# Last batch of an attention layer: one more half-group summed on GpSimd, second parts of splits by short-axis sums, roundings in pairs, and the merge's epsilon on VectorE

**Profile.** One profiled execution on the slowest core, in us unless ns is written; L12 is line 12 of the kernel. 1 busy time (PEld: TensorE's weight loads), 2 busy tenths in 40 slices (PEclk: granted clock), 3 DMA queues, 4 the chain that ended last, 5 costly groups with the idle time before them and its releaser, 6 DMA issues.

```text
span 1899.1 us, 26596 instructions
## 1 busy us (share of the span) xinstructions
PE 1850.7 (97%) x9314; PEld 1234.7 (65%) x9314; DVE 1449.6 (76%) x2510; ACT 1071.6 (56%) x1895; POOL 1079.7 (57%) x429
## 2 busy tenths in 40 slices
PE   7999997999999999999999999999999999999997
PEld 6888885455555555555555544777888888888886
DVE  6455765788888788888888866767797888888976
ACT  4222223566666666666666675656655755655654
POOL 1000003799999999989989885774333433333332
PEclk9999999999999999999999999999999999999999
DMA  7658549323344444433334213993011110210110
GB/s 271 229 213 244 210 159 220 79 63 66 65 83 90 90 90 84 90 72 67 66 72 90 101 60 109 321 332 107 23 45 47 43 44 22 67 44 22 45 45 24
DMA packets 120693, 200.08 MB, mean 105 GB/s; under 512 B 11126, under 2 KB 43894, under 8 KB 120054
## 3 DMA queue, kind: packets, MB, share of 16 engines
q1 hardware_dynamic: 120572, 198.58, 36.4%
HBM read 122.43 MB, written 75.50 MB: 104 GB/s over the span
## 4 chain that ended last, share of the span: by engine, by line
PE 89%; DMA 3%; POOL 2%; ACT 1%; SPq 1%; DVE 1%; issue 1%; DVEq 0%; POOLq 0%
PE att_sm L230 14%; PE prj_pj L599 13%; PE att_st L908 12%; PE att_o L922 12%; PE att_st L1766 9%; PE att_sm L1766 9%; PE att_den L935 4%; PE att_den L1786 3%; PE att_sm L1786 3%; PE att_st L1786 3%; PE att_o L1786 3%; DMA mrg_xt<-in_x 2%; ACT att_probs L832 1%; POOL mrg_xt L1158 1%; PE prj_tp L613 1%
## 5 line engine op out<-in xcount | busy, mean ns | idle before, releaser
L237 DVE TENSOR_REDUCE att_mx<-att_sm 128x1 f32<-128x512 f32 x1024 | 627.0, 683 | 159.1 <-PE att_sm L230 159.1
L832 ACT ACTIVATE att_probs<-att_st 128x512 f32<-128x512 f32 x1024 | 523.0, 606 | 277.5 <-PE att_st L908 274.1
L796 POOL TENSOR_TENSOR att_psum<-att_probs 128x2048 f32<-128x2048 f32 x94 | 430.4, 4578 | 131.8 <-ACT att_probs L832 131.8
L230 PE MATMUL att_sm<-att_ks,att_qs 96*128 96x512 f32 x1024 | 431.8, 423 | 14.5 <-DMA att_qs<-att_m_rows 13.5
L1623 POOL TENSOR_TENSOR ffn_a<-ffn_a,ffn_v 128x512 f32<-128x512 f32 x128 | 219.0, 1711 | 371.0 <-DVE ffn_v L1636 371.0
L908 PE MATMUL att_st<-att_qs,att_ks 98*128 98x512 f32 x1024 | 392.1, 405 | 4.3 <-ACT att_probs L832 3.8
L230 PEld LDWEIGHTS att_sm<-att_ks,att_qs 96*128 96x128 f32 x1024 | 193.3, 189 | 196.3 <-issue 88.0
L792 POOL TENSOR_TENSOR att_psum<-att_psum,att_probs 128x2048 f32<-128x2048 f32 x62 | 285.1, 4598 | 9.3 <-POOL att_psum L792 0.5
L922 PE MATMUL att_o<-att_probs,att_vg 128*32 128x512 f32 x2048 | 245.4, 597 | 0.0
L908 PEld LDWEIGHTS att_st<-att_qs,att_ks 98*128 98x128 f32 x1024 | 191.5, 190 | 77.7 <-ACT att_probs L832 35.7
L1572 ACT ACTIVATE ffn_g<-ffn_v,mrg_lower_bias 128x512 f32<-128x512 f32 x128 | 92.8, 725 | 226.0 <-DVE ffn_v L1636 223.1
(11 more groups left out here) (173 smaller groups left out, 3231.9 us busy)
## 6 DMA issues: line engine op xcount, KB each, us to landing
att_qs<-q_hi SPq DMA_DIRECT2D x64, 256.0 KB, 10.1
att_ks<-k_hi SPq DMA_DIRECT2D x32, 512.0 KB, 10.5
prj_xt<-in_x SPq DMA_DIRECT2D x8, 1024.0 KB, 11.7
k_hi<-prj_kh SPq DMA_DIRECT2D x8, 1024.0 KB, 5.0
k_lo<-prj_kl SPq DMA_DIRECT2D x8, 1024.0 KB, 7.7
v<-prj_vt SPq DMA_DIRECT2D x8, 1024.0 KB, 4.4
att_qs<-q_lo SPq DMA_DIRECT2D x32, 256.0 KB, 8.7
att_ks<-k_lo SPq DMA_DIRECT2D x16, 512.0 KB, 14.1
```

The costliest lines, as they stand in the source:

```text
L230: nc.tensor.matmul(self.sm_ps[i % RING][:], self.qs[g][0:STACK, half, j, st * P:(st + 1) * P], self.ks[g][0:STACK, j, th * NT:(th + 1) * N ...
L237: nc.vector.tensor_reduce(self.mx2[h % 2][:, i // SB, i % SB:i % SB + 1], self.sm_ps[i % RING][:], AX_X, ALU.max).then_inc(self.sm_read, 1)
L796: nc.gpsimd.tensor_tensor(total[:], probs[:, e % PS], probs[:, e % PS + 1], ALU.add).then_inc(sum_done, 1)
L832: nc.scalar.activation(probs[:, s % PS, j], st_ps[(GH * s + j) % SCORES % RING][:], ACT.Exp, scale=SCALE).then_inc(exp_done, 1)
```

**Old kernel.**

| what | value |
|---|---|
| median of 3 runs | 1903.71 us (1901.38 to 1904.84) |
| the profiled execution | 1900.85 us, span 1899.1 us |
| busy over the span: PE, DVE, ACT, POOL | 97%, 76%, 56%, 57% |
| chain of waits, 1148 to 1173: eight products of ones with a sum | 0.99 or 1.00 us |
| chain of waits, 1156 to 1171: sixteen products of ones with exponentials | 1.72, 1.85, 1.92 us |
| chain of waits: first projection of the merge begins | 1172.85 us |
| window 1200 to 1290 (merge): PE busy, DMA share, GB/s | 83.29 of 90.00 us, 0.92, 313 |
| window 760 to 1020 (attention): PE busy | 259.86 of 260.00 us |

**Task.**

```python
def attn(q, k, v, w_q, b_q, w_k, b_k, w_v, b_v, w_o, b_o):
    qh, kh, vh = proj(q, w_q, b_q), proj(k, w_k, b_k), proj(v, w_v, b_v)
    attn = softmax(einsum('bhsd,bhtd->bhst', qh, kh) / sqrt(32))
    out = einsum('bhst,bhtd->bhsd', attn, vh)
    return out.transpose(0, 2, 1, 3).reshape(B, S, 512) @ w_o.T + b_o

def ffn(x, w1, b1, w2, b2):          # float2fix rounds to multiples of 1/256
    h = float2fix(x @ w1 + b1)
    h = float2fix(pwlin_gelu_basic(h))
    return float2fix(h @ w2 + b2)

x = x + tanh(g_xattn[0]) * attn(layernorm(x), ctx, ctx, ...)
x = x + tanh(g_ffn[0]) * ffn(layernorm(x), ...)
```

**Patch.**

- GpSimd forms all sums of the last half-group but the one of its last two steps; TensorE takes only those two steps' exponentials directly.
- The second parts of the splits of w1 and wo are made by a sum over an axis of two (the raw number and its negated rounding, lying one behind the other in memory) in place of a subtraction, and begin at step 54 in place of 63. The first parts are stored negated, and so is the transposed input of the feed-forward pass. Weights are first copied within the device's memory.
- The rounding of w1 and wo on ScalarE comes two at a time after each even step, in place of one after each step; wo is loaded earlier.
- Variance plus epsilon moves from GpSimd to VectorE.

```diff
@@ attend_pass
     def added(b, q):
-        return PAIRS * b + q < PAIRS * BATCH - KT // 2 + 1
+        return not isinstance(b, int) or PAIRS * b + q < PAIRS * BATCH - 1
...
             for h in range(2, HALVES + 2):
+                if b == LAST and h == HALVES - 2:
+                    sp.wait_ge(pv_done, BSTEPS * b + SB * KT * (GROUPS - 1) + PS)
+                    mg.load_projection(sp)
...
-                    if BSTEPS * b + s >= PS and not (b == LAST and s - PS >= BARE):
+                    if BSTEPS * b + s >= PS:
                         act.wait_ge(sum_done, sums(BSTEPS * b + s - PS) + 2)
...
         def weigh_ones(b, q):
-            first, last = q % 4 < 2, q % 4 == 3
+            if not added(b, q):
+                for part in range(2):
+                    for j in range(GH):
+                        mm = nc.tensor.matmul(den_ps[j * DH:(j + 1) * DH], ones[:], probs[:, (2 * q + part) % PS, j],
+                                              start=False, stop=part == 1)
+                mm.then_inc(ones_done, 1)
+                return
+            first, last = q % 4 == 1, q % 4 == 3
...
-    HIGHS_AT, WO_AT, O_AT, LOWS_AT = 36, 54, 58, 63
+    HIGHS_AT, WO_AT, O_AT, LOWS_AT, BETWEEN = 36, 52, 58, 54, 5
...
     def early_highs(self, act, s):
         nc = self.nc
-        i = s - self.HIGHS_AT
-        if 0 <= i < 4 * KD:
+        if s % 2:
+            return
+        for i in range(s - self.HIGHS_AT, s - self.HIGHS_AT + 2):
+            if not 0 <= i < 4 * KD:
+                continue
...
     def early_lows(self, dve, s):
-        if s != self.LOWS_AT:
-            return
-        dve.wait_ge(self.wo_hi_done, KD)
-        nc.vector.tensor_tensor(self.wo_lo[:], self.wo_raw[:], words(self.wo_hi[:]), ALU.subtract).then_inc(self.wo_lo_done, 1)
-        self.o_low(dve, 0)
...
+        def low(out, pair, done):
+            with nc.allow_low_precision(reason="the second part of a split: a sum of two numbers, rounded as any second part is"):
+                nc.vector.tensor_reduce(out, pair.rearrange("p s n -> p n s"), AX_X, ALU.add, negate=True).then_inc(done, 1)
+
+        if s == self.LOWS_AT:
...
+            for i in range(4 * KD):
+                if i == self.BETWEEN:
+                    for k in range(KD):
+                        dve.wait_ge(self.wo_hi_done, k + 1)
+                        low(self.wo_lo[:, k], self.wo_pair[:, :, k], self.wo_lo_done)
+                k, cols = i // 4, slice(i % 4 * NT, (i % 4 + 1) * NT)
+                dve.wait_ge(self.w1_hi_done, i + 1)
+                if i:
+                    dve.wait_ge(self.w1_lo_done, i)
+                low(self.w1_lo[:, k, cols], words(self.w1[:, i + 1:i + 2 + self.PIECES:self.PIECES]), self.w1_lo_done)
+        if s == self.LOWS_AT + 9:
+            dve.wait_ge(self.lead.sum_done, sums(BSTEPS * BATCH - 3) + 2)
+            for n in range(2):
+                self.o_low(dve, n)
...
@@ merge_pass, GpSimd
-            pool.wait_ge(mg.aggr_done, TT * n + TT)
-            nc.gpsimd.tensor_tensor(rstd[:, 0], mv[:, :, 1], consts_t[:, 0], ALU.add).then_inc(mg.rstd_done, 1)
             pool.wait_ge(mg.rstd_done, 2 * n + 1)
-            nc.gpsimd.tensor_tensor(rstd[:, 1], rstd[:, 0], consts_t[:, 1], ALU.pow).then_inc(mg.rstd_done, 1)
+            nc.gpsimd.tensor_tensor(rstd[:, 1], rstd[:, 0], consts_t[:], ALU.pow).then_inc(mg.rstd_done, 1)
@@ merge_pass, VectorE
+            dve.wait_ge(mg.aggr_done, TT * n + TT)
+            nc.vector.tensor_scalar(rstd[:, 0], mv[:, :, 1], EPS, None, ALU.add).then_inc(mg.rstd_done, 1)
```

More of the change, by code:

```diff
@@ L100 @@
 LAST = BATCH - 1
-BARE = BSTEPS - KT + 2
 def sums(step):
@@ L749, in batch @@
                     mg.first_loads(sp)
-                if b == LAST and h % 2 and h < HALVES:
+                if b == LAST and h in (3, 5):
                     g = (h - 2) // SB
@@ L754, in batch @@
                 store(b, h - 2)
+                if b == LAST - 2 and h % 2 == 0:
+                    mg.copy_weights(sp, h // 2 - 1)
+                if b == LAST - 1 and h == 2:
+                    mg.copy_weights(sp, KD)
                 if more and h % 2:
@@ L936, in weigh_ones @@
                                       start=first, stop=last)
[L937 to L946, removed]
             mm.then_inc(ones_done, 1)
@@ L970, in step @@
             q = (s - ONES_LAG) // 2
-            if q >= 0 and q % 4 == 3 and added(b, q):
+            if q >= 0 and q % 4 == 3:
                 weigh_ones(b, q)
[L973 to L976, removed]
             for v in (s - 2, s - 1):
@@ L979, in step @@
                     weigh_v(b, v)
-            if q >= 0 and q % 4 in (1, 2) and added(b, q):
+            if q >= 0 and q % 4 in (1, 2):
                 weigh_ones(b, q)
@@ L1001, with __init__ @@
     XB = 3
-    HIGHS_AT, WO_AT, O_AT, LOWS_AT = 36, 54, 58, 63
+    PIECES = KD * FF // NT
+    HIGHS_AT, WO_AT, O_AT, LOWS_AT, BETWEEN = 36, 52, 58, 54, 5
     SQUARES_AT, NORMS_AT = 2, 7
     FFN_AT = 4
-    def __init__(self, nc, ctx, lead, x, oT, woT, bo, b1, wff, x2_out, xnT):
+    def __init__(self, nc, ctx, lead, x, oT, woT, bo, b1, wff, x2_out, xnT, w1_d, wo_d):
+        self.w1_d, self.wo_d = w1_d, wo_d
         self.nc, self.ctx, self.lead = nc, ctx, lead
@@ L1011, in __init__ @@
         self.inv = m.sb("inv", [P, NT // DH, 1])
-        self.consts_t = m.sb("consts_t", [P, 2, self.TT])
+        self.consts_t = m.sb("consts_t", [P, self.TT])
         self.stats = m.sb("stats", [P, self.TT, 6])
@@ L1027, in __init__ @@
         self.count = m.sb("count", [P, 1], I32)
+        self.copied = m.sem("copied")
         self.w1_in = [m.sem(f"w1_in{k}") for k in range(KD)]
@@ L1069, in place @@
         left, right = Mem(self.nc, self.ctx, "mrg"), Mem(self.nc, self.ctx, "mrg", side="right")
[L1070 to L1073, removed]
+        with ExitStack() as stack:
+            self.w1 = Mem(self.nc, stack, "mrg").sb("w1", [P, 2 * self.PIECES + 1, NT], F32R)
+        pieces = lambda at: self.w1[:, at:at + self.PIECES].rearrange("p (k j) n -> p k (j n)", k=KD)
+        self.w1_lo, self.w1_raw, self.w1_hi = pieces(0), words(pieces(1)), pieces(self.PIECES + 1)
+        left.sb("w1_lo_place", [P, KD, FF])
+        self.squares = left.sb("squares", [P, 2, D], BF16)
+        left.sb("w1_hi_place", [P, KD, FF])
         with ExitStack() as raw:
@@ L1083, in place @@
             with ExitStack() as raw:
-                self.wo_raw = Mem(self.nc, raw, "mrg").sb("wo_raw", [P, KD, D])
-            self.wo_lo = m.sb("wo_lo", [P, KD, D], F32R)
-            self.wo_hi = m.sb("wo_hi", [P, KD, D], F32R)
+                wo = Mem(self.nc, raw, "mrg").sb("wo", [P, 4, KD, D], F32R)
+            self.wo_lo, self.wo_hi, self.wo_raw, self.wo_pair = wo[:, 0], wo[:, 1], words(wo[:, 3]), words(wo[:, 1::2])
+            m.sb("wo_place", [P, 2, KD, D])
             self.o_lo = [m.sb(f"o_lo{i}", [P, KD, self.CH], F32R) for i in range(2)]
@@ L1089, in place @@
             self.gb = m.sb("gb", [P, D])
-            self.squares = m.sb("squares", [P, D], BF16)
             m = Mem(self.nc, mine, "mrg", side="right")
@@ L1098, in place, with copy_weights @@
         self.tp = [[st[1], st[2]], [att.o_ps, att.den_ps]]
-        self.early_loads = (self.load_first_weights, self.load_first_tokens, self.load_projection)
+        self.early_loads = (self.load_first_weights, self.load_first_tokens)
+    def copy_weights(self, sp, k):
+        if k < KD:
+            sp.dma_start(self.w1_d[k], self.wff[k]).then_inc(self.copied, DMA)
+        else:
+            sp.dma_start(self.wo_d, self.woT).then_inc(self.copied, DMA)
     def load_first_weights(self, sp):
         sp.dma_start(self.b1_t[:], self.b1).then_inc(self.b1_in, DMA)
+        sp.wait_ge(self.copied, DMA * (KD + 1))
         for k in range(KD):
-            sp.dma_start(self.w1_raw[:, k], self.wff[k]).then_inc(self.w1_in[k], DMA)
+            sp.dma_start(self.w1_raw[:, k], self.w1_d[k]).then_inc(self.w1_in[k], DMA)
     def load_first_tokens(self, sp):
-        for n in range(2):
-            self.load_x(sp, n)
+        self.load_x(sp, 0)
     def load_projection(self, sp):
         for k in range(KD):
-            sp.dma_start(self.wo_raw[:, k], self.woT.rearrange("(k p) d -> p k d", p=P)[:, k]).then_inc(self.wo_in[k], DMA)
+            if k == 0:
+                sp.dma_start(self.gb[:], self.bo.partition_broadcast(P)).then_inc(self.bo_in, DMA)
+            sp.dma_start(self.wo_raw[:, k], self.wo_d.rearrange("(k p) d -> p k d", p=P)[:, k]).then_inc(self.wo_in[k], DMA)
         self.load_o(sp, 0)
-        sp.dma_start(self.gb[:], self.bo.partition_broadcast(P)).then_inc(self.bo_in, DMA)
+        self.load_x(sp, 1)
         self.load_o(sp, 1)
@@ L1142, in constants @@
         nc = self.nc
-        nc.gpsimd.memset(self.consts_t[:, 0], EPS).then_inc(self.consts, 1)
-        nc.gpsimd.memset(self.consts_t[:, 1], -0.5).then_inc(self.consts, 1)
+        nc.gpsimd.memset(self.consts_t[:], -0.5).then_inc(self.consts, 1)
```

(49 more changed lines are left out.)

**After the run.** Slower: a run takes 0.51% more time than it did.

The changed kernel takes 1912.54 us (median of five, 1910.6 to 1915.1) against 1903.71 us for the kernel before (median of five, 1901.38 to 1904.84): a ratio of 1.0051, with a 95% interval of 1.004 to 1.0063. It is slower, by 8.8 us.

What follows compares the result with a forecast made beforehand. The prediction took TensorE to bound attention up to 1131 us, with the change acting behind that. Roundings -2.5, tail +5.5 and merge -4.5 summed to -1.5 us, so 1902 us, with a range of 1895.5 to 1906.5.

Steps and rivals of the forecast that it cites:

- Step 1: Two half-groups where ScalarE rounds w1, 2.76 us too long: roundings paired behind even steps, where ScalarE idles, fit; -2.5 us.
- Step 2: Last maxima to first projection: the late gather delays normalise and four sums, swallowing about 2.8 us TensorE saving; +5.5 us.
- 1.3 + 18.4 us of GpSimd: In the tail, after the gather: 1.3 us, then four sums of 4.6 us each behind normalise, 18.4 us.
- the one of 24 us: In the tail: the gather, behind twenty second parts (23 us) in VectorE's order, ends 24 us later than before.
- The last term: At the end of the tail: 3 us of TensorE, counted after the four GpSimd sums, before the first projection.
- Step 3: Merge: GpSimd's addition, 0.9 us sixteen times, leaves the chain; gain capped by TensorE's 6.7 us idle; -4.5 us.
- The prediction's own reason for a small gain: In the merge: the DMA share of 0.92 may hold some of the gain back.
- The strongest way to end slower: Merge stays held by its loads and gives only 1 us while the tail costs 7: about 1907 us.
- The other case it named: In the tail: if the gather did not hold GpSimd, the kernel would be near 1894 us.

**Why the prediction was wrong.**

The forecast was 1902 us, slightly faster than 1903.7, with 1906.5 as the upper end; the kernel took 1912.5. It named the mechanism that decided the outcome, and gave it less than half its size; and it counted a gain in the merge that did not come.

**The main cause.** In the last batch VectorE makes the second parts of w1 and wo from step 54 on, and the gather of that same step stands behind them in its program. So the gather starts 30.7 us behind the last maxima, where it used to start 0.7 us behind them. GpSimd waits 17.4 us for it ahead of its normalising product, ScalarE then 15.1 us for a sum, TensorE 15.2 us for exponentials. With the gather put ahead of the second parts, and nothing else changed, the kernel took 1895.7 us, 16.8 us less than the changed kernel and 0.43% under the kernel before, and no exponentials waited longer than 0.23 us for a sum. With GpSimd's extra sums undone and the gather left late, it took 1916.5 us, and the first projection came 58.5 us behind the last maxima in place of 55.0; so the extra sums were not what cost the time.

**Step 1, the roundings in pairs, -2.5 us: right in size.** The two half-groups in which ScalarE rounds w1 went from 55.92 to 53.11 us, -2.8 us. No run took this part alone.

**Step 2, the tail, +5.5 us: right in kind, mis-sized; it measured +12.8 us.** The count was 24 us until the gather is through, 1.3 + 18.4 us of GpSimd and 3 us of TensorE, 46.7 us. It was called a count from the last maxima, but its 24 us, and the 41.6 us that it was compared with, start at the old gather, 0.7 us later; the difference is not touched by that. Measured from the last maxima to the first projection: 30.71 to the start of the gather, 0.87 from there to the product that waits for it, 19.60 for GpSimd, 3.81 for TensorE, 54.99 us. The mis-sized term is the one of 24 us: from the last maxima to the end of the gather it measured 31.4 us. There are two reasons. Scaling the output bias on VectorE took 4.31 us in place of the 0.47 it had taken in the kernel before, since it now met GpSimd's running sum and ended 0.2 us behind it (GpSimd: 1126.66 + 9.32 = 1135.98 us; VectorE: 1131.96 + 4.31 = 1136.27 us). Moved behind the second parts, where GpSimd idled, it took 0.48 us again and the kernel 1908.2 us, 4.3 us less. And a short-axis sum over 1024 numbers took 1.24 us, not the 1.15 us carried over from a maximum over 512 numbers in PSUM at 0.61 us, and those of w1, each of which waits for the one before, started up to 1.34 us apart: twenty of them took 25.75 us, not 23.

The last term was counted as 3 us, from GpSimd's last sum to the first projection. That sum ended at 1182.41 us, but TensorE took it up only at 1183.54, behind its products with v; two blocks of products with ones, 2.68 us together, followed. So the four sums did not decide the end: behind the first of them, at 1168.64 us, the chain of waits runs through ScalarE and TensorE. TensorE was late there in part by its clock. These are windows of the changed kernel (stretch, length, then busy us of PE, PEld, DVE, ACT and POOL, the granted clock, DMA share, GB/s):

```profile
1140.00:1154.00 14.00, 13.31 (x67) 4.67 (x67) 13.38 (x12) 10.31 (x20) 5.29 (x2) 1.00 0.00 1
1154.00:1158.00 4.00, 0.05 (x1) 0.00 (x0) 3.69 (x4) 0.00 (x0) 0.00 (x0) 0.85 0.00 0
1158.00:1169.00 11.00, 0.00 (x0) 0.00 (x0) 5.89 (x8) 0.36 (x1) 6.05 (x3) 0.50 0.06 24
1169.00:1173.60 4.60, 4.31 (x18) 0.90 (x18) 0.00 (x0) 2.66 (x5) 4.46 (x2) 0.50 0.00 0
1173.60:1178.00 4.40, 4.18 (x20) 1.80 (x20) 0.00 (x0) 3.74 (x8) 4.40 (x2) 0.97 0.00 0
```

The clock was at 1.00 while TensorE worked, went to 0.50 (the lower of its two levels, 1.2 GHz) as it idled from 1154 to 1169 us, and was still there for the first 4.6 us of work: sixteen products with v took 3.64 us, where such a block otherwise takes 1.9. That is 1.7 us on the chain, of which the 1.13 us between the last sum and its use are the most that a faster TensorE could have given back (an estimate from these rows). What the clock cost was not isolated: with the gather first the clock stayed at 1.00 through the whole tail, and the same last term took 4.27 us, TensorE being late by a wait of 1.14 us for a transpose of VectorE.

**Step 3, the merge, -4.5 us: wrong; it measured +0.2 us.** The prediction took the 0.90 us of GpSimd's addition of epsilon, sixteen times, as a cost that would leave the chain. Most of it was waiting: with VectorE's second part moved from beside it, the same addition took 0.22 us, and eight additions of the same kind in the projection pass, on four numbers per partition, average 0.20 us. Moving the addition to VectorE left the wait behind. The power inherits it (1.57 us after, 0.92 before), and the addition on VectorE now waits for GpSimd's bias sums in turn: in the chunk at 1200 us it ends at 1201.63 us, and those end at 1201.61 us. With epsilon on VectorE alone, in the kernel before, the time stayed within noise (1901.5 against 1903.3 us, ratio 0.9994, interval 0.9982 to 1.0005) and the merge at 116.05 us.

What bounds the merge instead stays open. With VectorE's second part moved, addition and power together were 0.87 us shorter in the mean of sixteen chunks, and the merge still took 116.4 us. The prediction's own reason for a small gain, that the merge is held by its loads, has something for it: four loads of tokens make up 29.2 us of the chain of waits through it before and 30.2 us after. No run changed them.

The Trainium skill, page "SBUF — State Buffer", section "Who interferes with whom", states that VectorE in a two-port mode, which a scalar operation can enter, and GpSimd block each other fully, the one that issues first holding the shared ports for its whole instruction. The same section states that a VectorE instruction with two inputs in SBUF contends with a GpSimd instruction that reads SBUF. It also states that on this chip a `tensor_reduce` never contends. The traces agree on all three: the two scalar operations, epsilon's and the bias's, ended 0.02 and 0.3 us behind GpSimd's; the power took 1.55 us at 1201.78 us, beside a second part made from two SBUF inputs that ended at 1202.76, where its median was 0.71 us in the kernel before; and the second parts made by `tensor_reduce` took 1.24 us beside GpSimd's sums (1136 to 1145 us) and 1.24 us beside an idle GpSimd (1147 to 1161 us).

**The sum.** -2.5 + 5.5 - 4.5 = -1.5 was forecast; the three stages of the traces give -2.8 + 12.8 + 0.2 = +10.2 us, and the medians differ by 8.8 us. The strongest way to end slower was put at 1907 us, with 7 us for the tail and a merge that gives 1 us; both of its terms were still too kind. The other case it named, a gather that does not hold GpSimd, was put near 1894 us, 9.8 us under the kernel before; that kernel, built, took 1895.7, 7.6 us under it. What it lacks is the merge, where 4.5 us were counted and its trace shows 1.1.

What stays open: 3.3 us of the difference between the two profiled executions lie ahead of 384 us, in code that is the same; in the traces of three variants of the changed kernel the same point lies anywhere from 385.5 to 388.7 us, and in those of two variants of the kernel before at 384.2 and 385.3. And the merge took from 114.8 us, with the gather first, to 116.4 us in the seven traces, so that no difference of this size between two of them can be given a cause.

**What to carry to other kernels.**

Work put into an idle stretch of an engine that runs in program order is not free because the engine idles: ask which small operation on the way to somebody else now stands behind it, and put that one first. Here one call moved made 0.5% slower into 0.4% faster. And the duration of a tiny operation in a profile (0.9 us for two numbers per partition, when the same operation takes 0.2 us elsewhere) can be a wait in disguise: compare it with the same operation elsewhere before you count it as a gain. Moving the operation moved its work and left the wait.

**What was not expected of the hardware.**

A multiplication of 128x512 numbers on VectorE took 0.47 us beside an idle GpSimd. It took 4.31 us beside a pair of GpSimd sums that had begun 5.3 us before it, the second of them about 0.7 us before it, and ended 0.29 us behind that second sum: it waited for the whole of the running instruction. With the gather first it took 3.75 us and again ended 0.29 us behind the sum, while the gather's transpose, just ahead of it beside the same sum, took 0.67 us as in the kernel before. A `tensor_reduce` of the same size and more, beside the same kind of sum, was not slowed: 1.24 us beside it and without it. A sum over pairs of 1024 numbers in SBUF took 1.24 us, 2.0 times a maximum over 512 numbers in PSUM (0.61 us each in a run of eight). Successive ones, each of which waits for the one before, started 1.33 us apart; the four of wo, which do not wait for each other, 1.15 us apart.
